# A two-layer graph attention kernel: layer-1 values scaled in place in fp32, split into high and low parts by one instruction each

## The chip, the cores and the metric

The kernel runs on one core of a Trainium2 chip. The time is the device time of one execution in microseconds; before the change it was 917.33 us in the median of three runs (916.04 to 920.37). The core has TensorE (PE, matrix products), VectorE (DVE), ScalarE (ACT), GpSimd (POOL) and SyncE (SP, which issues the transfers here). Each engine works through its own instructions in order and waits on semaphores for the others.

## The reference

Eight graphs (batches) of 1024 nodes, 256 features. Two graph attention layers, the first with four heads of 128 features and an ELU, the second with one head of 256; then a residual and a layer norm:

```python
def gat_layer(x, mask, W, a_src, a_dst, bias, concat):
    xl = (x @ W).reshape(B, N, H, F)
    asrc = jnp.einsum('bnhf,hf->bnh', xl, a_src)
    adst = jnp.einsum('bnhf,hf->bnh', xl, a_dst)
    e = jax.nn.leaky_relu(asrc[:, :, None, :] + adst[:, None, :, :], NEG_SLOPE)
    e = jnp.where(mask[..., None], e, NEG_INF)
    attn = jax.nn.softmax(e, axis=1)
    out = jnp.einsum('bsdh,bshf->bdhf', attn, xl)
...
h = jax.nn.elu(gat_layer(x, mask, W1, att_src1, att_dst1, b1, concat=True))
h = gat_layer(h, mask, W2, att_src2, att_dst2, b2, concat=False)
return _layernorm(x + h)
```

## The kernel before

The softmax is factored: a weight is max(G, ug) x mask, with G a row over destinations and ug a factor per source node, and the source's own factor E = exp(a) is multiplied into the values xl. Nodes are cut into T = 8 blocks of 128. For each head u and destination block d, TensorE adds up eight products over the source blocks. To keep fp32 precision at f16 speed, weights p and values v are both held as two f16 parts, high and low, and each product is three (p_hi x v_lo, p_hi x v_hi, p_lo x v_hi; lines 500 to 502).

The program has a prologue, body -1, then bodies 0 to 8. Body i runs layer 1 of batch i, layer 2 of batch i - 1, and prepares batch i + 1. Bodies 1 to 6 are three turns of a loop of two bodies; 0, 7 and 8 are written out. A body has 40 slots; every engine has its own loop over the slots, and in each slot does what the order written there says:

- Slots 0 to 31: TensorE does layer 1 (four heads, eight blocks); VectorE makes the next head's weights (`weights1`, line 774), and spreads small work of other stages among them.
- Slots 32 to 39: TensorE does layer 2 of batch i - 1 (`aggregate2`) and, per slot, one block of `project2` (line 465), the input of the next layer 2, which ScalarE copies out in `copy_raw2` (lines 661 and 662) before the next block of `project2` may overwrite it. VectorE makes head 0's weights for batch i + 1 and does residual, layer norm and moments of the blocks that TensorE has finished; GpSimd takes the power -1/2 of the variance (line 720) and adds the bias to the residual's input (line 731).
- After slot 39, in slots 0 to 4 of the next body, a chain finds the layer-2 maximum: `column_max2` on VectorE (line 900), a transpose on TensorE (482), `row_max2` on VectorE (904), a spreading product on TensorE (486).

The changed helpers make the two parts of the layer-1 values of batch i + 1, one block n in slot 32 + n (in body -1 all eight blocks in slot 30). `finish_v1` on ScalarE multiplies the four heads of block n, each with its own factor, from `raw1` (fp32) into the high part, `v1s[..., 0, ...]` (f16; line 644), and signals `v1_hi`. `low_part1` on VectorE waits for that and computes raw1 x E - high part into `v1s[..., 1, ...]` (line 913), and signals `v1_lo`, for which TensorE waits in slot 0 of the next body. Line 641 and line 910 do the same for the column of ones, once per batch. In a slot ScalarE does copy_raw2, then normalise1 and the ELU passes (`elu_exp`, lines 602 to 606, up to slot 34), and finish_v1 last; VectorE does weights1, then a reciprocal, then low_part1, then residual, layer norm and moments. A second pass of the whole program without the split runs only when the inputs are out of range.

Of the kernel before, what the change touches and what calls it, by code (L numbers as in the profile page):

```python
# [5 lines left out]
ALU = mybir.AluOpType  # L6
ACT = mybir.ActivationFunctionType
# [23 lines left out]
def build_gat(nc, x, adj, W1, att_src1, att_dst1, b1, W2, att_src2, att_dst2, b2, out):  # L31
    B, N, D = x.shape
    H, F = att_src1.shape
    HF = H * F
    T = N // P
# [28 lines left out]
    with ExitStack() as ctx:  # L64
        def sb(name, shape, dt=F32):
            return ctx.enter_context(nc.sbuf_tensor(name, shape, dt))
# [22 lines left out]
        p = sb("p", [P, 2, T, N])  # L89
        x_t = sb("x_t", [P, XR, D])  # L90
        xT = sb("xT", [P, 2, 2, KC, P], F32R)
        raw1 = sb("raw1", [P, T, HF])
        raw2 = sb("raw2", [P, T, V2W])
        hT = sb("hT", [P, H, N])
        v1 = sb("v1", [P, T, H, VW])
# [4 lines left out]
        v1s = v1[:].rearrange("p t h v -> p (t h v)").bitcast(F16).rearrange("p (t h k v) -> p t h k v", t=T, h=H, k=2)  # L100
# [15 lines left out]
        E1 = sb("E1", [P, T, H])  # L116
# [28 lines left out]
        def one_pass(split, pass_ctx, semaphores):  # L145


            def sem(name):
                semaphores.append(nc.alloc_semaphore(f"{name}_{'split' if split else 'general'}"))
                return semaphores[-1]  # L150
# [49 lines left out]
            g1_stored = sem("g1_stored")  # L200
            G1_loaded = [sem(f"G1_loaded{q}") for q in range(2)]
            mask_copied = sem("mask_copied")
            v1_hi = sem("v1_hi")
            v1_lo = sem("v1_lo")
            bounds1_taken = sem("bounds1_taken")
# [379 lines left out]
            def _(act):  # L585
# [48 lines left out]
                def finish_v1(b, n, l1):  # L634

                    if n == 0:
                        act.wait_ge(E1_ready, b + 1)
                        act.wait_ge(v1_raw, (b + 1) * T)
                        if l1:
                            act.wait_ge(agg1_done, b * S1)  # L640
                        nc.scalar.mul(v1s[:, :, :, 0, F] if split else v1[:, :, :, F], E1[:], VSCALE)
                    dst = v1s[:, n, :, 0, 0:F] if split else v1[:, n, :, 0:F]
                    for q in range(H):
                        last = nc.scalar.activation(dst[:, q, :], raw1[:, n, q * F:(q + 1) * F], ACT.Copy, scale=E1[:, n, q:q + 1])  # L644
                    last.then_inc(v1_hi, 1)

                def finish_v2(i, n):
                    if n == 0:
# [15 lines left out]
                def body(i, par):  # L664
                    l1, l2, nxt = has(i)
                    for L in range(SLOTS + 1):
# [40 lines left out]
                        for n in range(T):  # L707
                            if nxt and L == v1_slot(i, n):
                                finish_v1(i + 1, n, l1)
# [51 lines left out]
            def _(dve):  # L761
# [144 lines left out]
                def low_part1(n, b):  # L906

                    dve.wait_ge(v1_hi, b * T + n + 1)
                    if n == 0:
                        nc.vector.scalar_tensor_tensor(out=v1s[:, :, :, 1, F], in0=E1[:], scalar=VSCALE,  # L910
                                                       in1=v1s[:, :, :, 0, F], op0=ALU.mult, op1=ALU.subtract)
                    for q in range(H):
                        last = nc.vector.scalar_tensor_tensor(out=v1s[:, n, q, 1, 0:F], in0=raw1[:, n, q * F:(q + 1) * F],  # L913
                                                              scalar=E1[:, n, q:q + 1], in1=v1s[:, n, q, 0, 0:F],
                                                              op0=ALU.mult, op1=ALU.subtract)
                    last.then_inc(v1_lo, 1)

                def low_part2(n, i):
                    dve.wait_ge(v2_hi, (i - 1) * T + n + 1)
# [6 lines left out]
                def body(i, par):  # L926
                    l1, l2, nxt = has(i)
                    for L in range(SLOTS + 2):
# [45 lines left out]
                        for n in range(T):  # L974
                            if split and nxt and L == v1_slot(i, n):
                                low_part1(n, i + 1)
# [72 lines left out]
        for split in (True, False):  # L1049
            semaphores = []  # L1050
            with ExitStack() as pass_ctx:
                one_pass(split, pass_ctx, semaphores)

            nc.clear_and_free_semaphores(semaphores)
            nc.all_engine_barrier()
# [27 lines left out]
```

## Time and profile before

| | |
|---|---|
| median of three runs | 917.33 us |
| profiled execution | 919.36 us, span 917.5 us |
| PE busy | 805.6 us (88%) |
| DVE busy | 752.0 us (82%) |
| ACT busy | 477.6 us (52%) |
| POOL busy | 198.8 us (22%) |
| chain that ended last | PE 40%, DVE 33%, issue 12%, ACT 7% |

The span is the time from the first to the last instruction. A busy share is an average over stages with different limits. In the chain, each step is followed back to what released it; "issue" is time in which an engine waited for nothing that the profile shows. In the timelines a row has the start, the length, the engine, the line, the operation with its tiles and shapes, and the count of instructions merged into the row; a bracket gives idle time before it and what ended that. Neighbouring instructions of one engine overlap a little, so the next may start before the length is over.

### The profile page before, as it was taken

How to read it: one execution, taken by the hardware profiler on the slowest of the kernel's cores; microseconds unless marked ns; L12 is line 12 of the kernel's file. 1: busy time of each engine (PE TensorE's matmuls, PEld its weight loads, DVE VectorE, ACT ScalarE, POOL GpSimd, SP SyncE). 2: the span in 40 equal slices, each digit the busy share in tenths (PEclk: the TensorE clock that was granted, in tenths of full speed). 3: DMA queues.
4: the chain of work that ended last, by engine and by line, in shares of the span. 5: the costliest groups of instructions: out<-in, count | busy, mean ns of one | idle time of the engine just before them, and what ended most of it. 6: DMA issues, size and time to landing. Idle time of an engine off the chain costs nothing.

```text
span 917.5 us, 25889 instructions
## 1 busy us (share of the span) xinstructions
PE 805.6 (88%) x9409; PEld 746.5 (81%) x9409; DVE 752.0 (82%) x1759; ACT 477.6 (52%) x1553; POOL 198.8 (22%) x199
## 2 busy tenths in 40 slices
PE   2568987999989997999989999899989999899772
PEld 2457976998889986998889987899889988888562
DVE  4498848898988977789898988989898989995573
ACT  1825765765447652675437653575538663543200
POOL 0001200230513123130422214131322214101122
PEclk9878999999999999899999999999999999999977
DMA  6433222423155123332135132542145131302112
GB/s 196 140 108 126 71 94 93 150 72 106 52 168 163 41 83 132 125 111 106 38 125 185 36 111 66 172 142 94 42 133 185 37 111 58 100 2 75 41 53 68
DMA packets 46749, 92.06 MB, mean 100 GB/s; under 512 B 5712, under 2 KB 32016, under 8 KB 45584
## 3 DMA queue, kind: packets, MB, share of 16 engines
q1 hardware_dynamic: 46608, 90.23, 29.6%
q8 instruction: 82, 1.34, 0.6%
q14 instruction: 59, 0.48, 0.2%
HBM read 73.27 MB, written 8.55 MB: 89 GB/s over the span
## 4 chain that ended last, share of the span: by engine, by line
PE 40%; DVE 33%; issue 12%; ACT 7%; DMA 3%; POOL 3%; DVEq 0%; SPq 0%; POOLq 0%; ACTq 0%
DVE p L774 12%; PE acc L500 9%; PE acc L501 8%; PE acc L502 8%; PE proj_ps L465 5%; DVE v L913 3%; PE proj_ps L442 3%; DVE v L923 3%; PE misc_ps L442 2%; PE htr_ps L451 2%; POOL rstd L720 2%; ACT v L644 2%; DVE p L782 2%; DVE y L823 2%; DVE mask L767 1%
## 5 line engine op out<-in xcount | busy, mean ns | idle before, releaser
L500 PE MATMUL acc<-v,p 128*128 128x129 f16 (+1 forms) x2560 | 508.9, 233 | 21.9 <-DVE p L774 13.2
L502 PE MATMUL acc<-v,p 128*128 128x129 f16 (+1 forms) x2560 | 508.1, 232 | 0.0
L501 PE MATMUL acc<-v,p 128*128 128x129 f16 (+1 forms) x2560 | 508.1, 231 | 0.0
L774 DVE SCALAR_TENSOR_TENSOR p<-G,ug,mask 128x1024 f32<-128x1024 f32 x256 | 326.6, 1279 | 2.1 <-DMA G<-g_rows 1.7
L500 PEld LDWEIGHTS acc<-v,p 128*128 128x128 f16 x2560 | 253.7, 99 | 32.6 <-issue 23.2
L501 PEld LDWEIGHTS acc<-v,p 128*128 128x128 f16 x2560 | 252.8, 99 | 15.2
L502 PEld LDWEIGHTS acc<-v,p 128*128 128x128 f16 x2560 | 251.1, 98 | 7.5
L591 ACT ACTIVATE z<-acc,rden 128x128 f32<-128x128 f32 x256 | 93.8, 367 | 135.4 <-DVE rden L787 132.7
L726 POOL TENSOR_SCALAR_AFFINE_SELECT mask<-mask 128x128 int8<-128x128 int8 x64 | 72.3, 1130 | 359.4 <-DVE mask L767 359.4
L465 PE MATMUL proj_ps<-w,hT 128*128 128x258 f32 x512 | 122.8, 382 | 7.3 <-ACT raw L662 6.0
L720 POOL TENSOR_TENSOR rstd<-rstd,halfpow 128x1 f32<-128x1 f32 x64 | 63.7, 995 | 291.6 <-DVE rstd L819 291.6
L465 PEld LDWEIGHTS proj_ps<-w,hT 128*128 128x128 f32 x512 | 92.2, 190 | 21.3 <-ACT raw L662 7.1
L913 DVE SCALAR_TENSOR_TENSOR v<-raw,E,v 128x128 f16<-128x128 f32 x256 | 76.5, 360 | 25.7 <-ACT v L644 25.4
L661 ACT ACTIVATE squares<-proj_ps 128x256 f16<-128x256 f32 x64 | 24.6, 384 | 139.9 <-PE proj_ps L465 139.9
L782 DVE SCALAR_TENSOR_TENSOR p<-G,ug,mask 128x1024 f32<-128x1024 f32 x64 | 81.2, 1279 | 2.5 <-DMA G<-g_rows 2.5
L451 PE MATMUL htr_ps<-ident,z 128*128 128x128 f32 x256 | 71.0, 282 | 11.9 <-ACT z L602 10.2
L644 ACT ACTIVATE v<-raw,E 128x128 f16<-128x128 f32 x256 | 80.5, 394 | 0.0
L731 POOL TENSOR_TENSOR y<-y,bias 128x256 f32<-128x256 f32 x64 | 62.8, 987 | 56.7 <-DMA y<-in_x_dram 56.5
L852 DVE TENSOR_TENSOR xT<-xtr_ps,xT 128x256 fp32r<-128x256 f32 x64 | 26.9, 421 | 37.0 <-ACT xT L613 36.8
L442 PE MATMUL proj_ps<-w,xT 128*128 128x264 f32 x336 | 55.2, 300 | 0.4
L631 ACT ACTIVATE squares<-raw 128x256 f16<-128x256 f32 x128 | 54.1, 423 | 2.3
L767 DVE TENSOR_SCALAR mask<-adj 128x1024 uint8<-128x1024 int32 x64 | 45.2, 706 | 6.9 <-DMA adj<-in_adj_dram 6.9
(97 smaller groups left out, 874.5 us busy)
## 6 DMA issues: line engine op xcount, KB each, us to landing
adj<-in_adj_dram SPq DMA_DIRECT2D x64, 512.0 KB, 4.3
G<-g_rows SPq DMA_DIRECT2D x40, 512.0 KB, 4.3
x_t<-in_x_dram SPq DMA_DIRECT2D x64, 128.0 KB, 4.6
mask<-mask SPq DMA_DIRECT2D x8, 1024.0 KB, 5.6
y<-in_x_dram SPq DMA_DIRECT2D x64, 128.0 KB, 2.9
out_dram<-y SPq DMA_DIRECT2D x64, 128.0 KB, 1.7
hT<-in_L_gnn_W_dram SPq DMA_DIRECT2D x2, 256.0 KB, 3.6
w<-in_L_gnn_W_dram SPq DMA_DIRECT2D x1, 512.0 KB, 7.8
```

Source lines behind the costliest of these rows:

```text
L442: last = nc.tensor.matmul(dst, xT[:, n % 2, x_part, c, :], w1[:, w_part, c, cols], start=(k == 0), stop=(k == len(steps) - 1))
L451: nc.tensor.transpose(htr_ps[:, (m % GB) * P:(m % GB + 1) * P], z0[:, m % 4, :], ident[:]).then_inc(htr_done, 1)
L465: last = nc.tensor.matmul(proj_ps[:, 0:V2W], hT[:, c, n * P:(n + 1) * P], w2[:, c, :], start=(c == 0), stop=(c == FC - 1))
L500: nc.tensor.matmul(dst, p_hi, v_lo, start=(s == 0), stop=False)
L501: nc.tensor.matmul(dst, p_hi, v_hi, start=False, stop=False)
L502: return nc.tensor.matmul(dst, p_lo, v_hi, start=False, stop=(s == T - 1))
L591: nc.scalar.activation(z0[:, m % 4, :], acc[m % 4][:, 0:F], ACT.Copy, scale=rden[:, m % 4:m % 4 + 1]).then_inc(z0_ready, 1)
L644: last = nc.scalar.activation(dst[:, q, :], raw1[:, n, q * F:(q + 1) * F], ACT.Copy, scale=E1[:, n, q:q + 1])
L720: nc.gpsimd.tensor_tensor(rstd[:, d % 4, 1:2], rstd[:, d % 4, 0:1], halfpow[:], ALU.pow).then_inc(rstd_ready, 1)
L774: nc.vector.scalar_tensor_tensor(out=p[:, (par + u) % 2, s, :], in0=G1[:, u % 2, :], scalar=ug1[:, par, 0, s * H + u:s * H + u + 1], in1=m ...
L782: nc.vector.scalar_tensor_tensor(out=p[:, par, s, :], in0=G2[:], scalar=ug2[:, 0, s:s + 1], in1=mask2[:, s, :], op0=ALU.max, op1=ALU.mult) ...
L913: last = nc.vector.scalar_tensor_tensor(out=v1s[:, n, q, 1, 0:F], in0=raw1[:, n, q * F:(q + 1) * F], scalar=E1[:, n, q:q + 1], in1=v1s[:, ...
```

## The change

`finish_v1` scales block n in place in `raw1`, in fp32, with four instructions as before; it then waits for its own last scaling (new semaphore `v1_scaled`) and writes the high parts of all four heads with one copy to f16. `low_part1` subtracts the high parts from the scaled fp32 values, four heads in one instruction, without a multiplication. The pass without the split keeps its old form.

```diff
+            v1_scaled = sem("v1_scaled")
...
-                    dst = v1s[:, n, :, 0, 0:F] if split else v1[:, n, :, 0:F]
+                    of_head = raw1[:, n, :].rearrange("p (h f) -> p h f", h=H)
+                    dst = of_head if split else v1[:, n, :, 0:F]
                     for q in range(H):
-                        last = nc.scalar.activation(dst[:, q, :], raw1[:, n, q * F:(q + 1) * F], ACT.Copy, scale=E1[:, n, q:q + 1])
-                    last.then_inc(v1_hi, 1)
+                        last = nc.scalar.activation(dst[:, q, :], of_head[:, q, :], ACT.Copy, scale=E1[:, n, q:q + 1])
+                    if not split:
+                        last.then_inc(v1_hi, 1)
+                        return
+                    last.then_inc(v1_scaled, 1)
+                    act.wait_ge(v1_scaled, b * T + n + 1)
+                    nc.scalar.copy(v1s[:, n, :, 0, 0:F], of_head).then_inc(v1_hi, 1)
...
-                    for q in range(H):
-                        last = nc.vector.scalar_tensor_tensor(out=v1s[:, n, q, 1, 0:F], in0=raw1[:, n, q * F:(q + 1) * F],
-                                                              scalar=E1[:, n, q:q + 1], in1=v1s[:, n, q, 0, 0:F],
-                                                              op0=ALU.mult, op1=ALU.subtract)
-                    last.then_inc(v1_lo, 1)
+                    nc.vector.tensor_tensor(v1s[:, n, :, 1, 0:F], raw1[:, n, :].rearrange("p (h f) -> p h f", h=H),
+                                            v1s[:, n, :, 0, 0:F], ALU.subtract).then_inc(v1_lo, 1)
```

## Rows read from the trace of the kernel before

**Rows 1.** Costliest groups: line, engine, operation, count | busy us, mean ns | idle before.
```profile
L913 DVE SCALAR_TENSOR_TENSOR v<-raw,E,v 128x128 f16<-128x128 f32 x256 | 76.5, 360 | 25.7 <-ACT v L644 25.4
...
L644 ACT ACTIVATE v<-raw,E 128x128 f16<-128x128 f32 x256 | 80.5, 394 | 0.0
```

**Rows 2.** Timeline of the start: VectorE, ScalarE, TensorE; start us, length us.
```profile
42.89 9.18 DVE L913 SCALAR_TENSOR_TENSOR v<-raw,E,v 128x128 f16<-128x128 f32 x32
51.98 10.85 DVE L774 SCALAR_TENSOR_TENSOR p<-G,ug,mask 128x1024 f32<-128x1024 f32 x9
...
41.47 9.43 ACT L644 ACTIVATE v<-raw,E 128x128 f16<-128x128 f32 x32
...
53.41 0.27 PE L500 MATMUL acc<-v,p 128*128 128x129 f16 x1 [12.28 <-DVE p L774]
```

**Rows 3.** Instructions near in form: ScalarE timeline, groups by form, VectorE timeline.
```profile
427.35 0.68 ACT L602 ACTIVATE z<-htr_ps,bias 128x512 f32<-128x512 f32 x1
428.06 0.63 ACT L604 ACTIVATE e<-z 128x512 f32<-128x512 f32 x1
...
L613 ACT CAST xT<-xtr_ps 128x256 fp32r<-128x256 f32 x64 | 23.0, 360 | 45.4 <-PE xtr_ps L419 45.3
...
482.71 0.68 DVE L795 SCALAR_TENSOR_TENSOR hT<-e,z 128x512 f32<-128x512 f32 x1
483.31 0.68 DVE L767 TENSOR_SCALAR mask<-adj 128x1024 uint8<-128x1024 int32 x1
```

**Rows 4.** Timeline of ScalarE, slots 38 and 39 of body 1; slot 39, bodies 3, 6.
```profile
243.57 0.38 ACT L661 ACTIVATE squares<-proj_ps 128x256 f16<-128x256 f32 x1 [2.48 <-PE proj_ps L465]
...
247.96 0.39 ACT L661 ACTIVATE squares<-proj_ps 128x256 f16<-128x256 f32 x1 [2.48 <-PE proj_ps L465]
...
248.59 1.27 ACT L644 ACTIVATE v<-raw,E 128x128 f16<-128x128 f32 x4
...
459.66 0.39 ACT L661 ACTIVATE squares<-proj_ps 128x256 f16<-128x256 f32 x1 [2.48 <-PE proj_ps L465]
...
771.59 0.39 ACT L661 ACTIVATE squares<-proj_ps 128x256 f16<-128x256 f32 x1 [2.48 <-PE proj_ps L465]
```

**Rows 5.** Timeline of VectorE: low parts of blocks 6, 7 and line 900, bodies 1, 3, 6.
```profile
246.96 1.12 DVE L913 SCALAR_TENSOR_TENSOR v<-raw,E,v 128x128 f16<-128x128 f32 x4
...
250.86 1.12 DVE L913 SCALAR_TENSOR_TENSOR v<-raw,E,v 128x128 f16<-128x128 f32 x4
...
256.68 0.16 DVE L900 TENSOR_REDUCE amax<-raw 128x1 f32<-128x8 f32 x1
...
462.58 1.62 DVE L913 SCALAR_TENSOR_TENSOR v<-raw,E,v 128x128 f16<-128x128 f32 x4
...
774.26 1.12 DVE L913 SCALAR_TENSOR_TENSOR v<-raw,E,v 128x128 f16<-128x128 f32 x4
```

**Rows 6.** Waits of TensorE over the whole span: us in total, times, longest us.
```profile
PE misc_ps L486 <- DVE arow L904: 14.0, 7, 2.3
...
PE misc_ps L482 <- DVE amax L900: 6.7, 6, 1.8
```

**Rows 7.** Timelines of ScalarE, TensorE and VectorE, slots 32 to 40 of body 0.
```profile
138.13 0.36 ACT L661 ACTIVATE squares<-proj_ps 128x256 f16<-128x256 f32 x1
...
152.42 0.39 ACT L661 ACTIVATE squares<-proj_ps 128x256 f16<-128x256 f32 x1 [0.94 <-PE proj_ps L465]
...
138.91 2.01 PE L465 MATMUL proj_ps<-w,hT 128*128 128x258 f32 x8 [1.69 <-ACT raw L662]
...
153.20 0.17 DVE L900 TENSOR_REDUCE amax<-raw 128x1 f32<-128x8 f32 x1 [0.55 <-ACT raw L662]
```

**Rows 8.** Timeline of VectorE (layer norm) and GpSimd (bias add), bodies 1 and 3.
```profile
248.40 0.43 DVE L823 TENSOR_SCALAR y<-y,mv,rstd 128x256 f32<-128x256 f32 x1
...
251.73 0.85 POOL L731 TENSOR_TENSOR y<-y,bias 128x256 f32<-128x256 f32 x1 [0.46 <-DMA y<-in_x_dram]
...
463.32 0.73 POOL L731 TENSOR_TENSOR y<-y,bias 128x256 f32<-128x256 f32 x1 [0.33 <-DMA y<-in_x_dram]
```

## The prediction

> **What bounds the kernel now.** I read in this order: the costliest groups, to see what the changed lines weigh; the chain that ended last, to see where they stand on the path; then the timelines of the three kinds of stage in which the changed helpers run, because their cost differs from one to the next.
>
> The groups say that the two changed lines are 256 short instructions each, one set on ScalarE (394 ns) and one on VectorE (360 ns), 64 blocks of four [rows 1]. Blocks run in eight places: all eight blocks in a row before batch 0 (the start), and one block per slot in slots 32 to 39 of bodies 0 to 6. I take the three kinds in turn.
>
> *Start.* ScalarE scales 32 pieces back to back from 41.47, VectorE follows one piece behind, and only then does VectorE make its first weights, at 51.98. TensorE sits idle for 12.28 us until the first weights arrive [rows 2]. Everything here is on the path: ScalarE, then VectorE, then TensorE.
>
> *Bodies 1 to 6.* TensorE runs the layer-2 products and project2 in slots 32 to 39 without a gap, one slot per 4.39 us: ScalarE's first instruction of a slot waits for it each time (243.57, 247.96) [rows 4]. VectorE has more to do than that leaves. Its low parts of blocks 6 and 7 start at 246.96 and 250.86, 3.90 apart, with no wait: it is catching up on work it fell behind with in slot 34 [rows 5]. It reaches the end of the body late, and there TensorE pays: its small transposes of the layer-2 maximum wait 6.7 us in all for line 900 and 14.0 us for line 904, both VectorE instructions at the head of the next body [rows 6]. So one moment counts in each of these bodies: when VectorE is through with the low part of block 7. What follows it up to line 900 is fixed (residuals, moments, a GpSimd power). From line 900 on, VectorE and TensorE move together, so an earlier end there is worth its full length as long as it is shorter than the two waits, 2.3 us and more a body.
>
> *Body 0* has no layer-2 products. TensorE and ScalarE alternate, project2 against copy_raw2 [rows 7].
>
> **The change part by part.**
>
> *The copy on ScalarE* (added, 64 times). No 128x512 copy to f16 is in the trace. The nearest row is a 128x512 fp32 pass over SBUF with a constant scale, 0.63 us; a cast half as wide takes 0.36 us [rows 3]. Below it cannot be under 0.36; above, it could cost as much as four more pieces of the old kind, 4 x 0.295 = 1.18 us (9.43 us for 32, rows 2). I take 0.63.
>
> *The added wait.* ScalarE waits for its own last scaling. The same pattern stands in the trace: the pass at 428.06 waits for the one that ended at 427.35 + 0.68 = 428.03, so 0.03 us, plus the overlap of about 0.09 between neighbours that is lost [rows 3]. Queued behind it on ScalarE are only the copy and then the next slot's copy_raw2.
>
> *The scalings* stay four, now fp32 in place: same form, same price. So v1_hi comes 0.03 + 0.63 = 0.66 us later in a block, and a block takes 1.27 + 0.03 + 0.63 - 0.09 = 1.84 us of ScalarE where it took 1.18.
>
> *VectorE's low part* becomes one 512-wide instruction with two tensor inputs. Line 795 has that shape: the next instruction starts 0.60 us after it [rows 3]. The four took 1.12 us, less the 0.08 by which the next starts early, 1.04 [rows 5]. Saved: 0.44 us a block, 28 us of VectorE's busy time. Bounds: 0.3 (half the width per element) to 1.04 (nothing saved).
>
> *Start, on the path.* The last block's copy ends at 41.47 + 7 x 1.84 + 1.93 = 56.28; 0.03 and 0.60 more for its low part, and the weights start at 56.91 instead of 51.98: **+4.9 us**. Nothing covers it: VectorE's next 11 us are weights in one unbroken run, for which TensorE waits.
>
> *Body 0.* ScalarE's slack is about 0.94 us a slot (its wait before the row at 152.42) against 0.66 more work, so these slots stay as long as they are, except slot 34, where copy_raw2 starts at 138.13 with no wait behind the ELU passes and TensorE waits 1.69 us for it: **+0.7 us**, which is carried to line 900, since that waits for the last copy_raw2 (the row at 153.20) [rows 7].
>
> *Bodies 1 to 6.* Slot 39 on ScalarE starts when TensorE lets it, at 247.96 in body 1, and its scalings at 248.59 [rows 4]. New start of the low part of block 7: 248.59 + 1.27 + 0.03 + 0.63 + 0.03 = 250.55. VectorE is there in time: 3.90 - 0.44 = 3.46 us of work against the slot's 4.39, so by slot 38 it has caught up and now waits for ScalarE, not the other way round. The low part ends at 251.15; it ended at 250.86 + 1.04 = 251.90. Gain 0.75 us, not the 2 us and more that five slots' savings would add up to. The same sum gives 1.27 in body 3 (459.66 + 3.19 = 462.85 against 462.58 + 1.54) and 0.52 in body 6 (774.78 against 774.26 + 1.04) [rows 4, 5]; bodies 2, 4 and 5, by the same two instructions, give 0.51, 0.63 and 0.75. Together **-4.4 us**. What is late next is line 904, still some 1.5 to 2 us behind TensorE.
>
> ScalarE's longer blocks do not reach TensorE here: it waits 2.48 us for TensorE in each slot [rows 4], so 0.66 is covered; if that cover were gone, each slot would grow by up to 0.66, 5 us a body.
>
> *GpSimd.* The row of body 3 shows the four low parts taking 1.62 us instead of 1.12 while GpSimd's bias add (463.32) runs into them [rows 5, 8]. The Trainium skill's page "SBUF — State Buffer", section "Who interferes with whom", says that a VectorE instruction with two SBUF inputs and a GpSimd instruction that reads SBUF exclude each other, the second waiting for the whole of the first. The trace agrees with 0.5 us in that row, and the rule speaks against the change: one wide instruction can be held whole. Where it would strike can be worked out: the bias add of block 7 came 251.73 - 248.40 = 3.33 us after the layer norm of slot 38 began (it waits for a load that follows that norm) [rows 8]; after the change that norm starts 0.39 us after slot 38's low part, which ends at 246.76, so at 247.15, and the bias add at 250.48, against 250.55 for the low part. This is too near to call; I give it to the low part and keep the other as a rival.
>
> **Sum.** +4.9 + 0.7 - 4.4 = +1.2 us. The profiled execution took 919.36 us (span 917.5, 1.9 around it), so 920.5 for such an execution; it lies 2.0 above the median of the three runs, 917.33, and on the median I forecast **918.5 us**, no change that can be told.
>
> **Rivals.**
>
> *The low part of block 7 loses to the bias add* in bodies 1, 3 and 5 (in the others the load lands later). Price 0.5 us each, 1.5 together: 920.0. For it: the 1.62 us row; against: it needs the bias add first, by 0.07 us.
>
> *The gain never reaches the end of the body* (the other side). If something between the low part of block 7 and line 900 holds its place, such as the GpSimd power, the loaded residual, or a collision in each body, then the -4.4 is gone and the start and body 0 remain: +5.6, 922.9. It decides from a loss of 0.5 to 0.75 us in each of the six. For it: the collisions are of just that size; against: all the instructions on that stretch follow the low part in VectorE's order.
>
> *The copy costs as much as four pieces*, 1.18 us: the start grows by 8 x 0.55 = 4.4 more, body 0 becomes ScalarE-bound at some 0.3 us a slot plus 0.55 in slot 34, about 3, and the gains shrink by 6 x 0.55 = 3.3. Together +11.9: 929. Against: the 0.63 row.
>
> *VectorE goes on setting the pace*, ScalarE's copies hidden as in slots 33 to 36, and the savings of five slots (5 x 0.44, plus collisions gone) all reach line 900: 2.9 us a body, 17.4 together, against +5.6: 905.5. For it: VectorE ran without a wait in slots 35 to 39; against: the arithmetic of slot 39 above, which needs only TensorE's and ScalarE's rows.
>
> *The start is hidden*: -3.8, 913.5. Against: the idle 12.28 us of TensorE.
>
> **How the numbers follow.** Chances: forecast 0.45 (917 to 919.5 by the bounds of copy and subtraction near their rows), bias-add collisions 0.25, gain lost 0.13, dear copy 0.04, VectorE's pace 0.05, start hidden 0.08. Half a per cent, about what a measurement of this kernel tells from no change, is 4.6 us: 912.7 to 921.9. Inside lie the first two and three quarters of the last: 0.76. Slower: 0.13 + 0.04 = 0.17. Faster: 0.05 and the rest, 0.07. The range of 914 to 923 takes in the forecast, the collisions and the lost gain, and leaves out the other three, 0.17.
>
> **What would show it.** VectorE's first weights near 57 instead of 52; 64 copies of about 0.63 us; in slots 38 and 39 of bodies 1 to 6 a wait of the low part for ScalarE, where there was none; TensorE's waits at lines 482 and 486 (before's numbering) smaller by about 4.4 us together; VectorE's busy time lower by some 28 us with next to nothing to show for it. The forecast is wrong if VectorE has no such wait in slot 39, if the start moves by less than 4 us or more than 6, or if body 0's slots get longer throughout.

## The result, and the profile after

The changed kernel took 923.85 us (median of 11 runs, 920.01 to 927.86) against 920.32 us for the kernel before in the same rounds (11 runs, 916.04 to 926.14): ratio 1.0045, 95% interval 1.0024 to 1.0066, so 2.2 to 6.1 us slower. The forecast was 918.5 on a median of 917.33, which is a ratio of 1.0013. The profiled execution of after took 924.55 us, its span 922.8 us.

Costliest groups of after by form; they answer to [rows 1]:

```profile
L646 ACT ACTIVATE raw<-raw,E 128x128 f32<-128x128 f32 x256 | 81.2, 395 | 0.0
...
L919 DVE TENSOR_TENSOR v<-raw,v 128x512 f16<-128x512 f32 x64 | 45.2, 706 | 53.7 <-ACT v L652 53.5
L652 ACT CAST v<-raw 128x512 f16<-128x512 f32 x64 | 39.6, 618 | 2.0
```

The scalings cost what they did, the copy is 0.62 us, and VectorE's low parts weigh 45.2 us instead of 76.5, but VectorE's idle time before them is 53.5 us where it was 25.4. VectorE's busy time fell by 24.4 us (752.0 to 727.6) and the time rose.

Timeline of the start: ScalarE's first scale column before, then after; VectorE and TensorE after. It answers to [rows 2]:

```profile
41.33 0.34 ACT L641 ACTIVATE v<-E 128x32 f16<-128x32 f32 x1
```

```profile
42.82 0.33 ACT L642 ACTIVATE v<-E 128x32 f16<-128x32 f32 x1
...
57.70 0.69 DVE L919 TENSOR_TENSOR v<-raw,v 128x512 f16<-128x512 f32 x1 [1.14 <-ACT v L652]
58.31 4.87 DVE L781 SCALAR_TENSOR_TENSOR p<-G,ug,mask 128x1024 f32<-128x1024 f32 x4
...
59.73 0.27 PE L501 MATMUL acc<-v,p 128*128 128x129 f16 x1 [17.11 <-DVE p L781]
```

From ScalarE's first scale column (41.33 in before, 42.82 in after; all that lies ahead of it is unchanged and moved between 41.3 and 43.7 over the profiles of this study) to the first product it was 12.08 us and is 16.91: +4.83 us.

TensorE's project2 blocks in slots 34 to 38 of body 0, after; they answer to [rows 7]:

```profile
140.30 2.01 PE L466 MATMUL proj_ps<-w,hT 128*128 128x258 f32 x8 [0.84 <-ACT raw L669]
144.67 2.58 PE L466 MATMUL proj_ps<-w,hT 128*128 128x258 f32 x8 [2.36 <-ACT raw L669]
148.18 3.78 PE L466 MATMUL proj_ps<-w,hT 128*128 128x258 f32 x8 [0.93 <-ACT raw L669]
152.80 3.67 PE L466 MATMUL proj_ps<-w,hT 128*128 128x258 f32 x8 [0.84 <-ACT raw L669]
157.31 2.01 PE L466 MATMUL proj_ps<-w,hT 128*128 128x258 f32 x8 [0.84 <-ACT raw L669]
```

The wait in front of the fourth block grew from 1.69 to 2.36 us, as the forecast had it. What it had not: the three blocks behind that wait take 1.3 to 1.9 times as long. The windows view over the same stretch (stretch and its length, then busy time of each engine, TensorE's granted clock, DMA share, GB/s) shows what changed:

```profile
143.00:146.00 3.00, 1.33 (x6) 1.19 (x7) 2.00 (x3) 2.94 (x11) 0.00 (x0) 0.99 0.00 0
146.00:149.00 3.00, 2.07 (x6) 1.19 (x5) 2.34 (x3) 2.13 (x8) 0.00 (x0) 0.50 0.00 0
149.00:152.00 3.00, 2.96 (x7) 1.77 (x6) 1.89 (x2) 0.81 (x2) 0.00 (x0) 0.50 0.00 0
152.00:155.00 3.00, 2.20 (x5) 1.83 (x6) 0.41 (x1) 2.52 (x8) 0.00 (x0) 0.50 0.00 0
155.00:158.00 3.00, 2.16 (x7) 1.33 (x7) 1.48 (x2) 1.49 (x6) 0.00 (x0) 0.80 0.00 0
```

The granted clock fell to 0.50, TensorE's lower level of 1.2 GHz, for some 11 us. From the first squares of slot 33 to the layer-2 maximum, body 0 took 21.97 us before (to the row at 153.20 of [rows 7]) and 26.67 after: +4.70. The rows, before and then after:

```profile
131.23 0.38 ACT L661 ACTIVATE squares<-proj_ps 128x256 f16<-128x256 f32 x1 [1.31 <-PE proj_ps L465]
```

```profile
136.32 0.38 ACT L668 ACTIVATE squares<-proj_ps 128x256 f16<-128x256 f32 x1 [0.66 <-PE proj_ps L466]
...
162.99 0.17 DVE L907 TENSOR_REDUCE amax<-raw 128x1 f32<-128x8 f32 x1 [0.35 <-ACT raw L669]
```

Slot 39 of body 1, ScalarE and VectorE, after; it answers to [rows 4, 5]:

```profile
257.82 0.39 ACT L668 ACTIVATE squares<-proj_ps 128x256 f16<-128x256 f32 x1 [1.83 <-PE proj_ps L466]
...
259.75 0.62 ACT L652 CAST v<-raw 128x512 f16<-128x512 f32 x1
...
260.41 0.69 DVE L919 TENSOR_TENSOR v<-raw,v 128x512 f16<-128x512 f32 x1 [0.52 <-ACT v L652]
```

The low part of block 7 starts 2.59 us after the squares of its slot and waits for ScalarE, as worked out. From the squares of slot 33 to the maximum the stages of bodies 1 to 6 are shorter by 0.92, 0.91, 1.39, 0.64, 0.94 and 0.53 us, 5.33 together, and TensorE's waits of [rows 6] by 4.9:

```profile
PE misc_ps L487 <- DVE arow L911: 13.0, 7, 2.3
...
PE misc_ps L483 <- DVE amax L907: 2.8, 3, 1.4
```

Sum of the three: 4.83 + 4.70 - 5.33 = +4.2 us, against 0.0045 x 920.3 = 4.1 timed. That close a match is in part luck, because each profile is one execution. Bodies 1 to 6 have the same code as in after in five of the runs below (block 2 alone back, TensorE kept busy, start and body 0 back, and the two of body 0 without the start); over those six profiles their stages take 211.58 to 214.00 us, 212.75 in the mean. With the old code, in before and two runs (one copy in slot 34, and the start alone on before), they take 215.92 to 217.84, 216.93 in the mean. By the means the third term is -4.2 and the sum +5.3, inside the timed 2.2 to 6.1.

### The profile page after: what moved, and what is told of

The parts are those of the page before. It is cut to its first block, busy times and chain, and to the rows that moved or that the text cites. A ratio compares the mean times of both kernels' runs of the same rounds, so it can differ in the third digit from the quotient of the medians.

```text
span 922.8 us, 25761 instructions
## 1 busy us (share of the span) xinstructions
PE 808.0 (88%) x9409; PEld 747.5 (81%) x9409; DVE 727.6 (79%) x1567; ACT 516.7 (56%) x1617; POOL 198.5 (22%) x199
## 4 chain that ended last, share of the span: by engine, by line
PE 46%; DVE 27%; issue 11%; ACT 8%; DMA 4%; POOL 3%; SPq 1%; DVEq 0%; POOLq 0%; ACTq 0%
DVE p L781 10%; PE acc L501 10%; PE acc L503 10%; PE acc L502 10%; PE proj_ps L466 8%; PE proj_ps L443 3%; DVE v L927 2%; PE misc_ps L443 2%; PE htr_ps L452 2%; POOL rstd L727 2%; ACT raw L646 2%; DVE p L789 2%; DVE mask L774 1%; DVE hT L802 1%; DVE y L830 1%
## 5 line engine op out<-in xcount | busy, mean ns | idle before, releaser
L466 PE MATMUL proj_ps<-w,hT 128*128 128x258 f32 x512 | 126.8, 391 | 7.9 <-ACT raw L669 6.6
L466 PEld LDWEIGHTS proj_ps<-w,hT 128*128 128x128 f32 x512 | 94.5, 195 | 23.6 <-ACT raw L669 8.2
L919 DVE TENSOR_TENSOR v<-raw,v 128x512 f16<-128x512 f32 x64 | 45.2, 706 | 53.7 <-ACT v L652 53.5
L646 ACT ACTIVATE raw<-raw,E 128x128 f32<-128x128 f32 x256 | 81.2, 395 | 0.0
L452 PE MATMUL htr_ps<-ident,z 128*128 128x128 f32 x256 | 70.8, 282 | 11.7 <-ACT z L603 9.9
L738 POOL TENSOR_TENSOR y<-y,bias 128x256 f32<-128x256 f32 x64 | 60.2, 946 | 51.8 <-DMA y<-in_x_dram 51.6
```

What stands on the lines that cost most here:

```text
L452: nc.tensor.transpose(htr_ps[:, (m % GB) * P:(m % GB + 1) * P], z0[:, m % 4, :], ident[:]).then_inc(htr_done, 1)
L466: last = nc.tensor.matmul(proj_ps[:, 0:V2W], hT[:, c, n * P:(n + 1) * P], w2[:, c, :], start=(c == 0), stop=(c == FC - 1))
L646: last = nc.scalar.activation(dst[:, q, :], of_head[:, q, :], ACT.Copy, scale=E1[:, n, q:q + 1])
```

## The experiments

Theory A: the price is the start (4.8 us) and, in body 0, a fall of TensorE's clock that follows the longer wait. Rivals are named with each run. All ratios are to the kernel before on the same chip in the same rounds.

**Block 2 alone back.** After, with the old form for the one block that stands in slot 34 of body 0.

```
+                    if split and isinstance(b, int) and b == 1 and n == 2:
+                        for q in range(H):
+                            last = nc.scalar.activation(v1s[:, n, q, 0, 0:F], of_head[:, q, :], ACT.Copy, scale=E1[:, n, q:q + 1])
+                        last.then_inc(v1_hi, 1)
+                        act.sem_inc(v1_scaled, 1)
+                        return
...
+                    if isinstance(b, int) and b == 1 and n == 2:
+                        for q in range(H):
+                            last = nc.vector.scalar_tensor_tensor(out=v1s[:, n, q, 1, 0:F], in0=raw1[:, n, q * F:(q + 1) * F],
+                                                                  scalar=E1[:, n, q:q + 1], in1=v1s[:, n, q, 0, 0:F],
+                                                                  op0=ALU.mult, op1=ALU.subtract)
+                        last.then_inc(v1_lo, 1)
+                        return
```

> The changed kernel, but block 2 of batch 1 (the one that ScalarE makes in slot 34 of body 0, right behind the ELU passes) keeps the old form: four writes of the f16 high part, four subtractions. Theory A (the longer wait of TensorE in that slot lets its clock fall): the wait before the fourth project2 goes back from 2.36 to about 1.7 us, the granted clock stays at 1.0 through slots 35 to 39, and body 0 gets about 3.4 us shorter (0.66 of the wait, 2.8 of the clock): the maximum at the head of body 1 comes at 4.9 us after before's instead of 8.3 (profile, less the difference in the lead-in), the time some 0.5 to 1 us above before. Theory B (the six other blocks' longer ScalarE work makes body 0 longer): only the 0.66 us goes, the clock still falls, time some 3 to 4 us above before.

Measured: 921.0 us, ratio 1.0013 (0.9993 to 1.0034). TensorE, slots 35 and 36 of body 0:

```profile
144.73 2.01 PE L466 MATMUL proj_ps<-w,hT 128*128 128x258 f32 x8 [1.69 <-ACT raw L675]
147.67 1.98 PE L466 MATMUL proj_ps<-w,hT 128*128 128x258 f32 x8 [0.93 <-ACT raw L675]
```

The wait is 1.69 again, the clock stays at 1.00, and the stage takes 21.98 us. In these profiles one block of 64 carries the whole 4.7 us of body 0, and seven longer blocks beside it cost nothing there. The profiled execution took 925.18 us all the same: TensorE's clock fell at three later heads of bodies, about 7 us in all (last section).

**One copy in slot 34 of the kernel before.** Nothing else of the change.

```
                     last.then_inc(v1_hi, 1)
+                    if split and isinstance(b, int) and b == 1 and n == 2:
+                        nc.scalar.copy(y[:, 0, :].bitcast(F16), raw1[:, n, :])
```

> The kernel before with one instruction added: a 128x512 copy to f16 into an unused tile, once, on ScalarE behind the last scaling of block 2 of batch 1 (slot 34 of body 0). Theory A: TensorE's wait there grows from 1.69 to about 2.35 us, its granted clock falls to 0.5 for some 10 us afterwards and this one 0.62 us instruction makes the span 3 to 3.5 us longer. Theory B: the clock stays and the span grows by 0.6 us.

Measured: 921.47 us, ratio 1.0010 (0.9984 to 1.0037), too wide to tell 3 us from none. In the profile one instruction of 0.62 us lengthens the stage by 3.09 us (21.97 to 25.06):

```profile
139.66 2.79 PE L465 MATMUL proj_ps<-w,hT 128*128 128x258 f32 x8 [2.21 <-ACT raw L664]
143.38 3.78 PE L465 MATMUL proj_ps<-w,hT 128*128 128x258 f32 x8 [0.93 <-ACT raw L664]
148.00 2.01 PE L465 MATMUL proj_ps<-w,hT 128*128 128x258 f32 x8 [0.84 <-ACT raw L664]
```

**TensorE kept busy in that wait.** After, with ten transposes of the identity, whose result nobody reads.

```
                         if l1 and L >= S1:
                             project2(i, L - S1)
+                        if split and first(i, 1) and l1 and L == S1 + 2:
+                            for k in range(10):
+                                nc.tensor.transpose(acc[0][:, 0:P], ident[:], ident[:])
```

> The changed kernel with ten 128x128 fp32 transposes of the identity added on TensorE, into an accumulator that is free there, behind project2's third block in slot 34 of body 0: they fill about 1.1 us of the wait and delay nothing. Theory A: the fourth project2 starts as late as in the changed kernel, but the clock stays at 1.0 and body 0 is 2.8 us shorter than there; time about 1 to 1.5 us above before. Theory B (the clock has nothing to do with the wait): no difference from the changed kernel, some 4 us above before.

Measured: 922.24 us, ratio 1.0022 (1.0000 to 1.0043); by time alone not to be told from after. The profile tells them apart:

```profile
144.58 2.01 PE L466 MATMUL proj_ps<-w,hT 128*128 128x258 f32 x8 [1.27 <-ACT raw L672]
147.52 1.98 PE L466 MATMUL proj_ps<-w,hT 128*128 128x258 f32 x8 [0.93 <-ACT raw L672]
```

The fourth block starts 4.37 us after the third, as in after (140.21 to 144.58, 140.30 to 144.67): ScalarE is just as late. Only the clock differs, and the stage takes 22.65 us instead of 26.67. Lateness itself costs 0.68 us, the clock 4.0.

**Start and body 0 back.** After, with the old form for batches 0 and 1 (the condition of the first experiment is now `b <= 1`).

> The changed kernel with the old form for all blocks of batches 0 and 1 (the start and body 0) and the new one for batches 2 to 7. By the account of the two profiles: the start's +4.8 and body 0's +3.5 us go, the -5.3 us of bodies 1 to 6 stays: 5.3 us faster than before (ratio 0.994). If instead the six bodies' gain depended on what the first two stages do, or was a matter of the one profile, the time is that of before.

Measured: 917.48 us, ratio 0.9953 (0.9933 to 0.9974): 4.3 us faster than before. The gain of bodies 1 to 6 is real, and what outweighed it stands in the blocks of batches 0 and 1.

**VectorE's half alone.** Before, with one subtraction in place of four, the multiplication left out.

```
-                    for q in range(H):
-                        last = nc.vector.scalar_tensor_tensor(out=v1s[:, n, q, 1, 0:F], in0=raw1[:, n, q * F:(q + 1) * F],
-                                                              scalar=E1[:, n, q:q + 1], in1=v1s[:, n, q, 0, 0:F],
-                                                              op0=ALU.mult, op1=ALU.subtract)
-                    last.then_inc(v1_lo, 1)
+                    nc.vector.tensor_tensor(v1s[:, n, :, 1, 0:F], raw1[:, n, :].rearrange("p (h f) -> p h f", h=H),
+                                            v1s[:, n, :, 0, 0:F], ALU.subtract).then_inc(v1_lo, 1)
```

> Before, with only VectorE's half of the change: one fp32 subtraction of the high part from the unscaled value per block, the multiplication left out, so the low parts are not the reference's; ScalarE writes the high parts as before (four steps, no copy). It prices what VectorE gains when ScalarE pays nothing. Theory A (ScalarE's longer block eats a part of the gain: it is paid at the start, in slot 34 of body 0, and where VectorE waits for the copy): start 0.5 us shorter instead of 4.8 longer, body 0 unchanged at 23.98 us from its first project2 to the layer-2 maximum, bodies 1 to 6 together 8 to 10 us shorter (about 3.0 from the last subtraction, 1.04 to 0.60 of pitch, and up to 1.1 each from the slots ahead), ratio 0.989 to 0.991. Theory B (bodies 1 to 6 can gain no more than the 5.3 us that the change gave them, since TensorE's own products pace them): ratio 0.993 to 0.995.

Measured: no comparable time. With these low parts the kernel's own guard ran its second, unsplit pass too (1900.55 us), so the expected ratio can't be judged; only the first pass is read, from the trace. Its start is 11.63 us (-0.45), body 0 21.98, and bodies 1 to 6 take 208.40 us where they took 217.04: -8.64, inside theory A's 8 to 10. Slot 39 of body 1 there:

```profile
250.14 0.69 DVE L912 TENSOR_TENSOR v<-raw,v 128x512 f16<-128x512 f32 x1 [0.47 <-ACT v L644]
```

VectorE waits for ScalarE even here. Against this one profile, the change's copy and wait take back 8.64 - 5.33 = 3.3 us in bodies 1 to 6 of after, and 3.2 to 5.6 over the six profiles with its code there, besides the start and body 0.

**The high parts earlier, old form.** Before, with ScalarE's blocks moved out of slot 34 and ahead of VectorE.

```
+            def v1_high_slot(i, n):
+                return L_GROW1 + 2 if first(i, 0) else S1 + (0, 0, 1, 1, 3, 4, 5, 6)[n]
...
-                            if nxt and L == v1_slot(i, n):
+                            if nxt and L == v1_high_slot(i, n):
                                 finish_v1(i + 1, n, l1)
```

> Before, with ScalarE's high parts moved to earlier slots of the layer-2 stage and nothing else: blocks 0 and 1 in slot 32, 2 and 3 in slot 33, none in slot 34 (which has the ELU), 4 to 7 in slots 35 to 38; VectorE's low parts stay in slots 32 to 39. Theory C (what costs time in these stages is that the high part of the slot comes last on ScalarE and VectorE stands behind it, 2.5 us in slot 34 and 0.9 us in slot 33 of each body): VectorE's waits for the high part, 25.4 us in the whole run, fall below 8, TensorE's wait of 1.69 us in slot 34 of body 0 goes below 0.8, its waits at the layer-2 maximum (6.7 and 14.0 us) halve, 8 to 15 us in all, ratio 0.984 to 0.991. Theory D (VectorE has slack there and its wait costs nothing, its own work of 3.9 us a slot and TensorE's products set the slots): ratio 0.997 to 1.003.

Measured: 897.35 us (896.08 to 900.11), ratio 0.9761 (0.9728 to 0.9794), more than theory C's 0.984 at best, and far from theory D. TensorE's waits in it:

```profile
PE proj_ps L469 <- ACT raw L666: 5.2, 6, 0.9
...
PE misc_ps L490 <- DVE arow L908: 2.3, 3, 1.2
...
PE misc_ps L486 <- DVE amax L904: 1.4, 1, 1.4
```

The two waits of [rows 6] fell from 20.7 to 3.7 us, VectorE has no wait for ScalarE left in any low part after the start, and the stages of bodies 1 to 6 take 198.14 us, 18.9 less. No instruction was made cheaper. This is the version that beats both kernels.

**The same with the new form in bodies 1 to 6.** The two edits above together.

> The old form for batches 0 and 1, the new form for the batches that bodies 1 to 6 prepare (this alone ran at 0.9953), and the high parts moved to earlier slots as in the run before it: 0 and 1 in slot 32, 2 and 3 in slot 33, none in slot 34, 4 to 7 in slots 35 to 38. Theory C: the two gains add where they are in different slots, ratio 0.978 to 0.988 and below the run with the old form in the earlier slots. Theory D, or two blocks of 1.84 us in slots 32 and 33 being more than ScalarE can place before its copies out of PSUM are late: ratio 0.993 to 1.000, with new waits of TensorE for ScalarE in slots 33 to 35.

Measured: 897.86 us, ratio 0.9761 (0.9729 to 0.9794). The stages take 1.7 us less (196.47), the layer-1 stretches between them 1.5 us more, for a cause that was not sought, and the time is the same: with the wait for the high part gone, VectorE's 21.8 us of saved work (753.7 to 731.9) are worth nothing that can be measured. Theory C's sum of two gains did not come: most likely both edits had bought the same wait.

**The start alone**, on before, and on the kernel with the earlier slots:

```
+                    if split and not (isinstance(b, int) and b == 0):
+                        for q in range(H):
+                            last = nc.scalar.activation(v1s[:, n, q, 0, 0:F], of_head[:, q, :], ACT.Copy, scale=E1[:, n, q:q + 1])
...
```

> The new form for batch 0 alone (the blocks ahead of the first aggregation), the old form for all others. Theory A: the first weights come 4.8 us later counted from the first layer-1 instruction of ScalarE, and nothing is given back, since batch 0's low parts are ready long before they are used after that; body 0's layer-2 stage as before (23.98 us from its first project2 to the maximum). Ratio 1.004 to 1.006. Rival (the start hides behind body 0's loads and is not paid): ratio 0.999 to 1.001.

> Before with the high parts in earlier slots (this alone ran at 0.9761, 897.35 us, spread 4 us), and the new form for batch 0 alone. It measures the start in a kernel whose executions differ little. Theory A: 4.83 us from the first scaling to the first product, nothing given back, ratio 0.9811 to 0.9825, 901 to 903 us. Rival (the start alone costs more than its own stretch, as the 1.0077 of the same edit on before would say): ratio 0.983 to 0.985.

Measured: 927.82 us, ratio 1.0077 (1.0046 to 1.0107), and 903.33 us, ratio 0.9814 (0.9773 to 0.9854). In both traces the start is 16.91 us, +4.83. Against 0.9761 the second is 0.0053 up, 4.9 us; the first's 7.1 us has 4.8 in its interval. The second's interval takes in the rival's 0.983 to 0.985 too, so the timing alone does not decide; its trace does. Behind the start, its stages (21.16 us in body 0, 198.25 in bodies 1 to 6) and its layer-1 stretches (460.5 in all) are within 0.1 us of those of the earlier slots without it (21.16, 198.14 and 460.6). The start is paid in full, nothing is given back, and nothing is added.

**Body 0 without the start, and with TensorE kept busy.** The change for all batches but batch 0; then the same with the ten transposes.

> The change for all batches but batch 0, whose blocks (the start) keep the old form: body 0 runs slot 34 with the longer block, bodies 1 to 6 as in the change. It asks whether the fall of TensorE's clock in body 0, seen in one execution of the change and in one of the copy in slot 34, is in the usual execution too. Theory A (it is): from the traces, 4.7 for body 0 and -5.3 for bodies 1 to 6, -0.6 us, ratio 0.998 to 1.001. Rival (it comes in some executions only, as the falls after the 2.0 to 2.3 us waits at the heads of the bodies do): 0.7 - 5.3 = -4.6 in the executions without it, ratio 0.995 to 0.998.

> The run before it, with ten identity transposes into a free accumulator on TensorE in the wait of slot 34 of body 0. Theory A: the clock stays at its upper level there, all project2 blocks take 2.01 us, and the time is 4.0 us below the run before it: 0.67 - 5.3 = -4.6 us, ratio 0.994 to 0.996. Rival: as far below the run before it as falls are rare there, 0 to 2 us, with both at 0.995 to 0.998.

Measured: 920.87 us, ratio 1.0002 (0.9973 to 1.0032), and 918.46 us, ratio 0.9977 (0.9950 to 1.0004). TensorE in slots 35 and 36, without the transposes and with them:

```profile
141.65 2.96 PE L466 MATMUL proj_ps<-w,hT 128*128 128x258 f32 x8 [2.36 <-ACT raw L675]
145.54 3.78 PE L466 MATMUL proj_ps<-w,hT 128*128 128x258 f32 x8 [0.93 <-ACT raw L675]
```

```profile
139.78 2.01 PE L466 MATMUL proj_ps<-w,hT 128*128 128x258 f32 x8 [1.27 <-ACT raw L678]
142.72 1.98 PE L466 MATMUL proj_ps<-w,hT 128*128 128x258 f32 x8 [0.93 <-ACT raw L678]
```

The means of twelve runs each are 921.25 and 918.73: 2.5 us apart, 1.8 either way (two standard errors of the difference, from standard deviations of 2.6 and 1.8). The profiled pair is 2.75 us apart in this stage (25.39 and 22.64). So work that computes nothing makes this kernel faster. Theory A expected 4.0, the rival 0 to 2; the runs show that the filling gains, and do not tell a fall in every execution from one that some executions lack. The fall was in all three profiles with an unfilled wait of 2.2 us or more there, and their stages were 3.1, 3.4 and 4.7 us longer; how often it is absent stays open.

## Why the prediction was wrong

*The start*: right. +4.9 forecast, +4.83 in every trace that has it.

*Copy, added wait, scalings, subtraction*: right to 0.02 us each (0.62 for 0.63; the copy at 259.75 begins 0.02 after its last scaling ends; the low part's pitch 0.59 for 0.60). VectorE's busy time fell by 24.4 us instead of 28: the low parts' rows fell by 31.3, and the layer norm's grew by 4.4 (last section). The rival of a dear copy is out by the 0.62.

*Body 0*: this is the step that failed. "These slots stay as long as they are, except slot 34 ... +0.7 us." The 0.67 us of longer wait is there to the hundredth, and ScalarE's slack does cover the other slots, as the first experiment shows. But the term took TensorE's block time as a constant. It measured 4.70 us in the profile, of which 4.0 are the granted clock at its lower level behind that wait, shown by filling the wait and leaving the lateness as it was. By time the filling is worth 2.5 us, 1.8 either way. With 0.7 there, the measured terms add up to +0.2 by the profiles of before and after, and to +1.3 by the means over the runs, where the forecast had +1.2.

*Bodies 1 to 6*: right in mechanism, and in size as far as the profiles can tell: -4.4 forecast, -5.33 by the profiles of before and after, -4.2 by the means over the runs. The low part of block 7 starts where the sum put it, by the copy of block 7, in body 1 to 0.01 us. The rival that VectorE goes on setting the pace is out by that row, since VectorE stands waiting 0.52 us in slot 39; the rival that the gain never reaches the end of the body is out by the shorter stages.

*The bias-add collision*: "too near to call" was right, and the choice between the two was luck. In after the low part of block 7 came first in all six bodies, in body 1 by 0.19 us (260.41 against GpSimd's 260.60). In the five runs with the same code in bodies 1 to 6 the bias add came first or level in 13 of 30 bodies; the low part then took 1.12 to 1.26 us instead of 0.69, and the stage 0.3 to 0.6 us more than in after, where the rival priced 0.5. Body 1 of the run with TensorE kept busy, where the stage took 34.87 us instead of 34.36:

```profile
256.16 0.73 POOL L741 TENSOR_TENSOR y<-y,bias 128x256 f32<-128x256 f32 x1 [0.39 <-DMA y<-in_x_dram]
...
256.22 1.22 DVE L922 TENSOR_TENSOR v<-raw,v 128x512 f16<-128x512 f32 x1 [0.78 <-ACT v L655]
```

It also came in bodies 2, 4 and 6, for which the prediction said that the load lands later. This is much of why the gain of bodies 1 to 6 differs from profile to profile.

*The base*: the forecast stood on 917.33, and the kernel before ran at 920.3 to 921.0 in all later rounds. This moved the absolute number by 3 us, and the range of 914 to 923 stood on the same base; it says nothing on the change.

The rivals had no case in which a wait changes the speed of the engine that waits. "Body 0's slots get longer throughout" was named as a sign that the forecast is wrong. What came is near it: three blocks of eight got longer, by the clock and not by ScalarE's work.

## What to carry to other kernels

Price a longer wait of TensorE by what follows it, not by its length: look for its granted clock behind similar waits in the trace, and where it may fall, keep the blocks that make it wait out of that slot. Before making the engine behind a wait faster, ask who releases it: moving 49 unchanged blocks to earlier slots brought 2.4%, while 24 us less work behind the same wait brought some 4 us in bodies 1 to 6 and a loss over the whole. An edit that trades a busy engine's work for an idle one's must be summed stage by stage, since at the start, where both stand in one chain, every tenth of it is paid.

## What the runs showed that was not expected

*The clock falls at the heads of some bodies too*, in both kernels, and what decides which was not found. Windows of after behind the waits at line 487, which is line 486 in [rows 6]:

```profile
272.00:276.00 4.00, 4.00 (x73) 3.98 (x70) 3.80 (x15) 1.82 (x7) 0.00 (x0) 1.00 0.60 212
374.00:378.00 4.00, 3.50 (x29) 3.36 (x30) 3.78 (x14) 0.73 (x2) 0.00 (x0) 0.58 0.73 269
582.00:586.00 4.00, 3.00 (x24) 2.92 (x25) 3.90 (x9) 0.79 (x3) 0.00 (x0) 0.61 0.79 294
```

```profile
269.73 0.38 PE L487 MATMUL misc_ps<-ident,arow 1*128 1x1 f32 x2 [2.01 <-DVE arow L911]
...
374.50 0.47 PE L487 MATMUL misc_ps<-ident,arow 1*128 1x1 f32 x2 [2.27 <-DVE arow L911]
...
583.00 0.58 PE L487 MATMUL misc_ps<-ident,arow 1*128 1x1 f32 x2 [2.28 <-DVE arow L911]
```

In after the clock fell behind two of six such waits, in the profile of before behind one of six (2.28 us; five of 2.27 passed without). Each fall cost 1.4 to 3.0 us: the layer-1 stretches behind them took 69.3 us in bodies 3 and 5 of after and 70.8 in body 3 of before, against 67.8 in body 5 of before, which has none. With the earlier slots no such wait is over 1.2 us, no head of bodies 1 to 7 shows a fall, and the six runs lie within 4 us of each other, where 17 runs of the kernel before in the same rounds span 11.

*The layer norm pays for the bias add as well as the low part.* Slots 38 and 39 of body 1, VectorE and GpSimd, after; they answer to [rows 8]:

```profile
253.36 0.68 DVE L830 TENSOR_SCALAR y<-y,mv,rstd 128x256 f32<-128x256 f32 x1
...
261.41 0.42 DVE L830 TENSOR_SCALAR y<-y,mv,rstd 128x256 f32<-128x256 f32 x1
```

```profile
253.16 0.73 POOL L738 TENSOR_TENSOR y<-y,bias 128x256 f32<-128x256 f32 x1 [0.38 <-DMA y<-in_x_dram]
...
260.60 1.08 POOL L738 TENSOR_TENSOR y<-y,bias 128x256 f32<-128x256 f32 x1 [0.39 <-DMA y<-in_x_dram]
```

Begun just behind the bias add, the norm takes 0.68 us instead of 0.42; over all 64 its mean rose from 432 to 500 ns, 4.4 us of VectorE's busy time. In every profile all norms over 0.5 us overlap a bias add. The bias add itself took 1.08 us instead of 0.73 where the low part was ahead of it. The Trainium skill's page "SBUF — State Buffer", section "Who interferes with whom", lists this kind of one-input VectorE instruction (`tensor_scalar`) among those that can take the port pair which GpSimd shares, when their operands meet its conditions, and says that issue order decides who blocks. The norm behind the bias add and the bias add behind the low part agree with that order. The norm at 261.41 does not show it: it begins while the bias add is still recorded as running (to 261.68) and is not longer, though GpSimd's recorded spans are rough. No run here tells ports from other causes.
